# A ring of four PSUM banks for a projection, three tiles normalised by their own statistics, and 36 tiles gathered ahead in place of 47

## The edit

Four banks in place of two receive the projection, and the high and low parts of the turned tile lie in a ring of four; turning runs two tiles ahead of the projection in place of one, and the low part is made three tiles ahead in place of two. Tiles 0 to 2 of the edges are normalised with statistics computed from the gathered rows themselves, in place of columns gathered from the source table. Gathered during stage 1 are 36 tiles of x (28 slots and 8 in `x_in`), not 47; the other 44 follow in stage 2, 22 in 9 groups in place of 11 in 6. The core of the diff:

```diff
-    XO = 7
-    XS = 32
+    XS = 28
     XI = 8
-    XA = XO + XS + XI
+    OWN = GR
+    XA = XS + XI
...
-        proj_ps = bank[2:4]
+        proj_ps = bank[2:6]
...
+        def ring_view(r):
+            return slice(None), r % 2, slice(None), slice(r // 2 * P, (r // 2 + 1) * P)
...
-                for t in range(XA + 11 * (G - 2) // 6, XA + 11 * (G - 1) // 6):
-                    gp.wait_ge(normed, t - (XS if t >= XA + XS else XA - XO) + 1)
-                    gp.wait_ge(x_got2[x_sem(t)[0]], x_sem(t)[1] - 16)
+                for t in range(XA + 22 * (G - 2) // 9, XA + 22 * (G - 1) // 9):
+                    gp.wait_ge(normed, t - (XS if t >= XA + XS else XA) + 1)
+                    if x_sem(t)[1] > 32:
+                        gp.wait_ge(x_got2[x_sem(t)[0]], x_sem(t)[1] - 16)
                     gp.sem_inc(pool_gate, 1)
                     gather_x(t)
...
+                if t < OWN - 1:
+                    act.wait_ge(own_ready, 1)
+                    by, to = own_b[:, t:t + 1], rstdT[:, NT + t:NT + t + 1]
+                else:
+                    act.wait_ge(src_got[G % 2][r > 0], 16 * ((GR - 1) ** (r > 0)) * (G // 2 + 1))
+                    by, to = ssrc[:, G % TB, r, H:H + 1], ssrc[:, G % TB, r, H + 1:H + 2]
+                act.activation(xn[:, r % 2, :], x_slot(t), ACT.Identity, bias=by, scale=to).then_inc(normed, 1)
...
-                wait(pe, v_done, t - 1)
-                ps = proj_ps[r % 2]
+                wait(pe, v_done, t - 1 if isinstance(t, int) and t >= ET - 2 else t - 3)
+                ps = bank_of(t, r)
...
-                    turn2(t + 1, (r + 1) % GR)
+                    turn2(t + 2, (r + 2) % GR)
                     project(t, r)
...
+            for t in range(OWN - 1):
+                ve.wait_ge(x_got2[x_sem(t)[0]], x_sem(t)[1])
+                ve.bn_stats(bn_all[:, NG1, t, :], x_slot(t)).then_inc(stats_done, 1)
             group1(NG1 - 2, 0, 16 * (NG1 // 2))
...
-                if not last or r < GR - 2:
-                    low2(t + 2, r)
+                if not last or r < GR - 3:
+                    low2(t + 3, (r + 3) % GR)
```

More of the change, by code:

```diff
@@ L95, in build @@
     FS = 4
-    XO = 7
-    XS = 32
+    XS = 28
     XI = 8
     TB = 4
-    XA = XO + XS + XI
-    MORE = 6
+    OWN = GR
+    XA = XS + XI
     NB = FULL + TN
@@ L175, in build @@
         xTlo = sb("xTlo", [P, 2, C, GR * P], F32R)
-        bn_all = sb("bn_all", [P, NG1, GR - 1, 6])
+        bn_all = sb("bn_all", [P, NG1 + 1, GR - 1, 6])
         xsum = sb("xsum", [P, NG1])
@@ L181, in build @@
         raw_s = sb("raw_s", [P, NT, 2 * H])
[L182 to L186, removed]
+        meanT = sb("meanT", [P, NT + OWN])
+        varT = sb("varT", [P, NT + OWN])
+        difT = sb("difT", [P, NT + OWN])
+        stdT = sb("stdT", [P, NT + OWN])
+        rstdT = sb("rstdT", [P, NT + OWN])
+        own_b = sb("own_b", [P, OWN])
         dst_tab = sb("dst_tab", [P, NT, H])
@@ L191, in build @@
         xg = sb("xg", [P, 2, GR, D])
-        xg_more = sb("xg_more", [P, MORE, D])
+        xg_more = sb("xg_more", [P, 4, D])
         sdst = sb("sdst", [P, TB, GR, H])
@@ L348, in build @@
         tail_out = sem("tail_out")
+        own_ready = sem("own_ready")
         x_main = x[0:FULL * P, :].rearrange("(p j) d -> p j d", j=FULL)
@@ L389, in x_sem @@
         def x_sem(t):
[L391 to L402, removed]
-        def x_slot(t):
[L406 to L415, removed]
-                return xg_more[:, i - 8, :]
[L417 to L422, removed]
@@ new lines, in x_sem @@
+            j = t if t < XS else t - XS if t < XA else (t - XA) % XS
+            return j, 16 * (1 + sum(u % XS == j for u in range(XS, min(t, XA - 1) + 1)) + sum((u - XA) % XS == j for u in range(XA, t + 1)))
+        def x_slot(t):
+            if XS <= t < XA:
+                return x_in[:, (t - XS) // 2, t % 2, :]
+            i = t if t < XS else (t - XA) % XS
+            if i < 8:
+                return xg[:, i // GR, i % GR, :]
+            if i < 12:
+                return xg_more[:, i - 8, :]
+            if i < 16:
+                return prod[:, i - 12, :, :].rearrange("p h d -> p (h d)")
@@ L423, in x_slot @@
             if i < 20:
-                return (tailrow, fixrow)[i - 18][:, 0:D]
+                return Wsb[:, i - 16, :, :].rearrange("p h d -> p (h d)")
+            if i < 22:
+                return awb[:].rearrange("p h d -> p (h d)")[:, (i - 20) * D:(i - 19) * D]
             if i < 24:
[L426 to L430, removed]
@@ L431, in x_slot, with bank_of @@
-            return (wbb[:], zrow[:, 0:D])[i - 30]
+                return (wbb[:], zrow[:, 0:D])[i - 22]
+            if i < 26:
+                return mB[:].rearrange("p h q -> p (h q)")[:, (i - 24) * D:(i - 23) * D]
+            return (tailrow, fixrow)[i - 26][:, 0:D]
         def qm_tile(b, k):
             return (vbuf, carry)[b][:, k, :]
+        def ring_view(r):
+            return slice(None), r % 2, slice(None), slice(r // 2 * P, (r // 2 + 1) * P)
+        def bank_of(t, r):
+            return proj_ps[r - 2 if isinstance(t, int) and t >= ET - 2 else r]
@@ L599, in _ @@
             gp.sem_inc(pool_gate, 1)
-            for i in range(GR):
-                gather_x(XO + 1 + i)
+            for t in range(GR):
+                gather_x(t)
             gp.wait_ge(shift_ready, 1)
@@ L613, in _ @@
             gp.wait_ge(prod2_ready, C)
-            early = (0, *range(9, 24), 28, 29, 30, 31, 5, 6, 7, 8)
-            for n, i in enumerate(early):
-                gp.wait_ge(lo1_done, 8 + 2 * n)
+            early = (8, 9, 10, 11, 12, 13, 14, 15, 4, 5, 6, 7, 20, 21, 22, 23, 24, 25, 26, 27)
+            for n, t in enumerate(early):
+                gp.wait_ge(lo1_done, 8 + 5 * n // 2)
                 gp.sem_inc(pool_gate, 1)
-                gather_x(XO + i)
+                gather_x(t)
             gp.wait_ge(Whi_ready, C)
@@ L621, in _ @@
             gp.wait_ge(Wlo_ready, 1)
[L622 to L628, removed]
+            gp.sem_inc(pool_gate, 1)
+            for t in range(16, 20):
+                gather_x(t)
             for j in range(XI):
@@ L634, in _ @@
                 gp.sem_inc(pool_gate, 1)
-                gather_x(XO + XS + j)
+                gather_x(XS + j)
             for b in range(2):
@@ L655, in _ @@
                 gather_dst(G, b)
-                for t in range(XA + 11 * (G - 2) // 6, XA + 11 * (G - 1) // 6):
-                    gp.wait_ge(normed, t - (XS if t >= XA + XS else XA - XO) + 1)
-                    gp.wait_ge(x_got2[x_sem(t)[0]], x_sem(t)[1] - 16)
+                for t in range(XA + 22 * (G - 2) // 9, XA + 22 * (G - 1) // 9):
+                    gp.wait_ge(normed, t - (XS if t >= XA + XS else XA) + 1)
+                    if x_sem(t)[1] > 32:
+                        gp.wait_ge(x_got2[x_sem(t)[0]], x_sem(t)[1] - 16)
                     gp.sem_inc(pool_gate, 1)
                     gather_x(t)
-            gp.wait_ge(normed, XA + 20)
             ch.link(gp.memset(fixrow[:], 0.0))
@@ L746, in norm_tile @@
                 act.wait_ge(x_got2[x_sem(t)[0]], x_sem(t)[1])
-                act.wait_ge(src_got[G % 2][r > 0], 16 * ((GR - 1) ** (r > 0)) * (G // 2 + 1))
                 wait(act, t2_done, t - 1)
-                act.activation(xn[:, r % 2, :], x_slot(t), ACT.Identity, bias=ssrc[:, G % TB, r, H:H + 1],
-                               scale=ssrc[:, G % TB, r, H + 1:H + 2]).then_inc(normed, 1)
+                if t < OWN - 1:
[5 more added lines that the diff above has]
+                act.activation(xn[:, r % 2, :], x_slot(t), ACT.Identity, bias=by, scale=to).then_inc(normed, 1)
             def high2(t):
                 act.wait_ge(t2_done, t + 1)
-                wait(act, mm_done, t - 1)
-                act.activation(xThi[:, t % 2, :, 0:P], xt_ps[t % 2].rearrange("p (c n) -> p c n", c=C),
+                wait(act, mm_done, t - 3)
+                act.activation(xThi[ring_view(t % GR)], xt_ps[t % 2].rearrange("p (c n) -> p c n", c=C),
                                ACT.Copy).then_inc(hi2_done, 1)
@@ L778, in ternary_out @@
                 act.activation(upT[:].rearrange("p c f -> p (c f)"), misc_ps[0].bitcast(BF16)[:, 0:C * F], ACT.Copy).then_inc(tern_ready, 1)
-                act.activation(dnT[:], misc_ps[1].bitcast(BF16)[0:F, 0:D], ACT.Copy).then_inc(tern_ready, 1)
+                act.activation(dnT[:], misc_ps[0].bitcast(BF16)[0:F, D:2 * D], ACT.Copy).then_inc(tern_ready, 1)
+            norm_tile(0)
+            norm_tile(1)
+            high2(0)
+            norm_tile(2)
+            high2(1)
             act.wait_ge(ab_ready, 1)
@@ L784, in _ @@
             onehots(0)
[L785 to L789, removed]
+            high2(2)
+            norm_tile(3)
+            high2(3)
+            exps(0)
+            norm_tile(4)
+            for t in range(GR):
+                distances(t + GR)
+            onehots(1)
+            for G in range(1, NG):
                 for r in range(GR):
```

(91 more changed lines are left out.)

## The program it belongs to

```python
xl = layernorm(x)
Wx = xl @ Ws[h] + Wb[h]
s = Wx[dst] @ a_w[h, :d] + Wx[src] @ a_w[h, d:] + a_b[h]
alpha = segment_softmax(leaky_relu(s, 0.2), dst, n)
gnn[h] = segment_sum(alpha[:, None] * Wx[src], dst, n)
x = x + concat(gnn)
x = x + ffn(layernorm(x))      # 512 -> 64 -> 512, ternary weights, inputs rounded to 8 bits
```

## Where the time went without the edit

| what | before |
|---|---|
| time, median of 3 | 663.12 us |
| the profiled execution's own time | 665.52 us |
| its span | 663.6 us |
| TensorE matmul busy | 540.5 us (81%) |
| VectorE busy | 553.5 us (83%) |
| ScalarE busy | 435.4 us (66%) |
| GpSimd busy | 416.6 us (63%) |
| mean granted TensorE clock | 0.819 of full speed |
| TensorE idle ahead of the projection, put down to VectorE's v | 10.8 us in all |

### Profiler output for the unedited kernel

One profiled execution on the slowest core, in us unless ns is written; L12 is line 12 of the kernel. 1 busy time (PEld: TensorE's weight loads), 2 busy tenths in 40 slices (PEclk: granted clock), 3 DMA queues, 4 the chain that ended last, 5 costly groups with the idle time before them and its releaser, 6 DMA issues. The chain is left out here.

```text
span 663.6 us, 11521 instructions
## 1 busy us (share of the span) xinstructions
PE 540.5 (81%) x2848; PEld 399.9 (60%) x2848; DVE 553.5 (83%) x1502; ACT 435.4 (66%) x1016; POOL 416.6 (63%) x390
## 2 busy tenths in 40 slices
PE   5699989848998999999989999910677778788885
PEld 3466666635777777887868878700454445455553
DVE  7889888856878797988979979841789999999996
ACT  3288777734665665666656666212888899999994
POOL 4643354657577777777777775006777777777740
PEclk9699999959899999999989999955556675765555
DMA  8588898630233532344523443253699999999952
GB/s 234 185 281 288 311 301 272 214 89 5 84 101 100 177 121 85 100 166 136 191 84 101 149 148 99 100 197 48 110 266 298 292 297 299 302 297 299 287 166 97
DMA packets 54658, 122.39 MB, mean 184 GB/s; under 512 B 19449, under 2 KB 19449, under 8 KB 52200
## 3 DMA queue, kind: packets, MB, share of 16 engines
q1 hardware_dynamic: 31432, 86.64, 36.7%
q0 software_dynamic: 23200, 35.48, 25.4%
HBM read 87.41 MB, written 43.26 MB: 197 GB/s over the span
## 5 line engine op out<-in xcount | busy, mean ns | idle before, releaser
L951 PE MATMUL bank_pair<-Whi,xThi 128*128 128x512 f32 x320 | 134.8, 421 | 10.8 <-DVE vbuf L1282 10.8
L952 PE MATMUL bank_pair<-Wlo,xThi 128*128 128x512 f32 x320 | 128.0, 400 | 0.0
L589 POOL DMA_INDIRECT ssrc<-src_table,gather_i x80 | 85.0, 1062 | 28.0 <-issue 22.9
L594 POOL DMA_INDIRECT sdst<-dst_table,gather_i x80 | 86.7, 1084 | 24.4 <-issue 24.1
L755 ACT ACTIVATE xThi<-bank_pair 128x512 fp32r<-128x512 f32 x80 | 47.6, 595 | 78.8 <-PE bank_pair L933 74.5
L955 PE MATMUL bank_pair<-Whi,xTlo 128*128 128x512 f32 x320 | 87.0, 394 | 0.0
L951 PEld LDWEIGHTS bank_pair<-Whi,xThi 128*128 128x128 f32 x320 | 61.7, 193 | 23.3 <-ACT xThi L755 6.9
L955 PEld LDWEIGHTS bank_pair<-Whi,xTlo 128*128 128x128 f32 x320 | 60.8, 190 | 13.4
L952 PEld LDWEIGHTS bank_pair<-Wlo,xThi 128*128 128x128 f32 x320 | 62.1, 194 | 10.6
L696 ACT ACTIVATE xThi<-bank_pair 128x512 fp32r<-128x512 f32 x80 | 44.6, 592 | 30.7 <-PE bank_pair L872 30.5
L1216 DVE TENSOR_TENSOR xTlo<-bank_pair,xThi 128x512 fp32r<-128x512 f32 x80 | 54.7, 684 | 10.3 <-ACT xThi L755 10.2
(11 more groups left out here) (276 smaller groups left out, 1336.7 us busy)
## 6 DMA issues: line engine op xcount, KB each, us to landing
x_in<-in_x SPq DMA_DIRECT2D x54, 512.0 KB, 5.4
edge_rows<-row SPq DMA_DIRECT2D x19, 1064.0 KB
out<-prod SPq DMA_DIRECT2D x39, 512.0 KB, 5.1
xg<-in_x SPq DMA_DIRECT2D x15, 512.0 KB, 6.2
row<-in_x SPq DMA_DIRECT2D x9, 512.0 KB, 7.2
ssrc<-src_table,gather_i POOLq DMA_INDIRECT x80
sdst<-dst_table,gather_i POOLq DMA_INDIRECT x80
wide<-in_L_gnn_Ws SPq DMA_DIRECT2D x4, 256.0 KB, 5.8
```

Source lines behind the costliest of these rows:

```text
L589: gp.indirect_dma_start(ssrc[:, G % TB, r, :], None, src_table, bass.IndirectOffsetOnAxis(ap=gather_i[:, G, 1, r:r + 1], axis=0), bounds_c ...
L594: gp.indirect_dma_start(sdst[:, G % TB, r, :], None, dst_table, bass.IndirectOffsetOnAxis(ap=gather_i[:, G, 0, r:r + 1], axis=0), bounds_c ...
L951: pe.matmul(ps[:], hi, Whi[:, c, :], start=(c == 0), stop=False)
L952: pe.matmul(ps[:], hi, Wlo[:, c, :], start=False, stop=False)
```

## Forecast, written ahead of the run

The prediction took GpSimd's issue of gathers in stage 2 to bound the kernel. Its terms, 13.8 - 5.1 + 2.0 - 3.0 = +7.7 us with stage 3 unchanged, gave 670.5 us, between 663 and 677 us.

## Timing with the edit

The kernel now needs 1.5% more time.

The changed kernel takes 672.83 us (median of 4 runs, 672.51 to 673.27) where the kernel before takes 662.62 us (median of 4, 658.35 to 664.78). The ratio is 1.0152, with a 95% interval from 1.0116 to 1.0187: slower by about 10 us. The profiled execution of the changed kernel spans 671.2 us, against 663.6 us before; these are 7.6 us apart and not 10, as the profiled execution of the kernel before (665.52 us) was itself 2.9 us above its median. The ratios further down leave out runs over 1.5% slower than the fastest of the same kernel, which are one of ten with 11 gathers left out and two of ten with both edits; without them the medians of these two kernels are 658.62 and 656.11 us.

What follows compares the result with a forecast made beforehand.

Steps and rivals of the forecast that it cites:

- That GpSimd and not TensorE paces the groups: Stage 2: GpSimd issues gathers back to back, 1.38 us each, with one pause of 5.08 us, and VectorE waits for them.
- Ten gathers at 1.38 us, 13.8 us: Stage 2: 10 of the 11 moved gathers of x come ahead of the last table gather, adding 13.8 us.
- The pause of 5.1 us given back: Stage 2: freed slots let GpSimd run on without its one pause, saving 5.1 us.
- The last eight tiles 3 us faster: From the last scores to the last row, 26.7 us before: projections run further ahead save about 3 us.
- Some 2 us of extra work on VectorE at the end of stage 1: Ahead of the tables: three statistics of about 0.6 us each and two small VectorE operations add some 2 us.
- a small gain from fewer gathers there: Stage 1: eleven fewer gathers may save a little, counted in the range without a size.
- Stage 3 unchanged: Stage 3 was claimed to take the same time as before, adding nothing to the sum.
- The terms of stage 2: Stage 2: 13.8 us for ten more gathers, less 5.1 us for the pause and 3.0 us for the last eight tiles.
- The rival of the forecast: Stage 2: TensorE sets the pace, the ring absorbs 14.9 us of waits, ending near 650 us; faster by over 0.5%: 0.12.

Runs made afterwards that it cites:

- both edits: The changed kernel with 11 gathers of x left out in stage 2 and, from tile 4 on, the wait for v as with two banks; 656.96 us.
- the five later kernels: The changed kernel, that kernel with 11 gathers left out, with the two-bank wait, with both edits, and the kernel before with gathers moved alone; 656.96 to 673.29 us.
- the later 19 runs: Runs of the unchanged kernel before, taken beside the four experiments; median 662.14 us.

## Looking back

### Why the prediction was right in its direction and cause, and what it mis-sized

The main cause of the 10 us is the number of gathers that GpSimd has to issue in stage 2 ahead of the last one of the tables: 201 in place of 191. It issues one every 1.39 us without a pause in the changed kernel, and the scores of a group, and with them v and the row, wait for its gathers. Three measurements show it. Leaving 11 gathers out of the changed kernel (their tiles are then computed from older rows) takes it from 672.83 to 658.85 us. Moving the 11 gathers alone, with everything else of the kernel before kept, takes that from 662.14 to 669.45 us. And holding each projection back as with two banks leaves the changed kernel at 673.29 us. Of the 10.7 us between 662.14 and 672.83 us the move so explains 7.3; the other 3.4 us come with the statistics and the new order of the first tiles, and are told below.

- That GpSimd and not TensorE paces the groups was read from the trace of before, where it paused once in 267 us although VectorE waited 14.9 us for its gathers between 250 and 430 us and TensorE only 5.8 us for a bank. This held, with 201 and with 191 gathers, with the ring and without: in none of the five later kernels did GpSimd pause in that stretch.
- Ten gathers at 1.38 us, 13.8 us: they measured 1.388 us each. The price was good, but the other 190 took 0.011 us more each than the 1.377 us before, which adds 2.2 us that the sum had not. The five later kernels lie between 1.380 and 1.388 us, and what makes it differ is not shown.
- The pause of 5.1 us given back: it was, in each of the five kernels that gather 36 tiles ahead. The pause was a wait for the slot of an early tile.
- The last eight tiles 3 us faster, since projections would be further ahead: this is the term that was furthest off. From the last scores to the last row it took 26.4 us, 0.3 us less than the 26.7 us before. VectorE ran those tiles nearly back to back already in the kernel before, where it stood idle for 2.5 us of the 26.7, so TensorE's lead had little to shorten. In the changed kernel its idle time there is 2.9 us, most of it (2.1 us) behind a small matmul of the edge count. From the last table gather to the last row, all six kernels take between 29.4 and 29.7 us, with and without the ring.
- Some 2 us of extra work on VectorE at the end of stage 1, and a small gain from fewer gathers there, left in the range and out of the sum: the three statistics are there as one row of 1.88 us, but by the estimate below both halves were larger, and they nearly cancel. The moment of the first table gather does not show it directly, as the same stage 1 put it anywhere from 133.80 to 138.42 us in four profiles. Estimate: a profiled execution's distance from its kernel's median is put down to what lies ahead of that moment, for the kernel before 138.18 - (665.52 - 662.14) = 134.8 us. Then the four kernels with the changed stage 1 lie at 135.2 to 135.6 us (for the two with gathers left out with the medians 658.62 and 656.11 us), and the kernel with the gathers moved alone at 132.2 us. So the 11 gathers fewer gave back about 2.6 us, and the statistics together with the new order of the first tiles cost about 3.4 us, which is also the distance of the medians, 669.45 and 672.83 us. It takes for granted that what lies behind that moment lasts equally long in every execution; how the 3.4 us divide between statistics and order stays open.
- Stage 3 unchanged: from the last row to the end of the span it is 229.2 us before and 228.4 us after, and 227.5 to 229.3 us in the four other kernels, so it held within about 1 us.
- The terms of stage 2 measured as 13.9 + 2.2 - 5.1 - 0.2 = +10.8 us, where 13.8 - 5.1 - 3.0 = +5.7 us were forecast, and stage 1 comes out as about +0.8 us in place of +2.0 us and stage 3 as -0.8 us in place of nothing. The whole forecast, 7.7 us against 10.2 us measured (10.7 us against the later 19 runs), came nearer than its stage 2 did because the errors of stages 1 and 3 went the other way, and that part of the agreement is luck.
- The rival of the forecast, that TensorE sets the pace and the ring absorbs VectorE's waits for the gathers, asked for about 650 us. Those waits grew from 32.4 to 53.0 us in the whole run: they are the gathers' lateness, seen from VectorE, and the buffer behind them did not take them away.

The ring did what it was built for, in its own place: TensorE's idle time for a freed bank, 10.8 us before, is gone. But ahead of the turning of the next tile TensorE now idles 32.1 us in the whole run, where it was 7.8 us: 19.7 us behind the tile that ScalarE normalises, and 12.4 us behind the low part, which is made by the same VectorE that waits for the scores. With each projection held back as with two banks TensorE idles 19.7 us for the bank and 13.1 us ahead of the turning, 32.8 us in all, so the ring changed the place of that idle time and not its sum. Why the normalised tile comes late was not followed further.

### What to carry to other kernels

Count the gathers of the engine that issues them, and look at the gaps between them, not at its busy share: 78% busy with no gap over 0.31 us was saturation here, and every gather put into that stage cost its full 1.39 us. Here a prefetch in an earlier stage was worth the issue slots that it kept out of the paced stage: 11 gathers fewer gave stage 1 back about 2.6 us (an estimate), and ten more cost stage 2 13.9 us. And before a buffer is deepened for an engine that waits, follow the wait to its source: this one began at a third engine, and was only moved.

### What the runs showed of the hardware

A gather of 128 rows of 2 KB (a tile of x) and one of 128 rows of 40 or 32 bytes (the tables) occupy GpSimd for the same 1.00 us, with 0.30 us to the next; about one in four takes 1.2 to 1.5 us, which makes the mean 1.38 to 1.39 us from one gather to the next. What lengthens these is not shown. The Trainium skill, page "DMA: Bandwidth & Descriptors", section "Anatomy of one DMA — SWDGE (gpsimd) path", gives a DMA of this path about 2.0 us plus its bytes over 436 GB/s, most of it the receipt of the write, and calls the generation of descriptors small and variable. The median of 2.4 us from issue to landing of the source table's gathers in the changed kernel's trace is near its 2.0 us. For back-to-back indirect gathers the issue is not small: the trace has at least 1.3 us of it for each, and the time of stage 2 follows from that.
